# Graph convolution merged into the last recurrent step, on single PSUM banks

### Which function is being tuned?

```python
def _L1_gnn_ref(x, adj, mask, weight, w_ih, w_hh, b_ih, b_hh):
    A = (adj != 0).astype(x.dtype)
    h = x
    for l in range(weight.shape[0]):          # 5 steps
        m = jnp.einsum('bnd,de->bne', h, weight[l])
        agg = jnp.einsum('bij,bid->bjd', A, m)
        h = _gru_cell(agg, h, w_ih, w_hh, b_ih, b_hh)
    return h * mask[..., None]

def _L2_gnn_ref(X, adj, W, b):
    adj_hat = adj + jnp.eye(N, dtype=adj.dtype)
    d = jnp.sum(adj_hat, axis=-1) ** (-0.5)
    adj_norm = d[..., :, None] * adj_hat * d[..., None, :]
    H = jnp.matmul(adj_norm, X)
    out = jnp.einsum('bnf,of->bno', H, W) + b
    return jax.nn.relu(out)

...
h = jnp.maximum(_layernorm(x, axis=-1), 0.0)
x = x + _L1_gnn_ref(h, adj, nodemask, ...)
h = jnp.maximum(_layernorm(x, axis=-1), 0.0)
x = x + _L2_gnn_ref(h, adj, L2_gnn_W, L2_gnn_b)
```

### Which lines change?

The convolution's segment starts in tick 16 * 4 + 5 = 69, five ticks behind the start of the last recurrent step (64), instead of in tick 80. Its banks change with that, since the gate products hold 0 to 3: the adjacency is transposed into bank 6, the aggregate goes to bank 7, the projection to bank 5, and the transposed states of the last step all to bank 4. Each of these is now one bank, so its writer waits for the reader of the group just before (`g` in place of `g - 1`). The adjacency is loaded from memory into `edges`, which has room for every group, once the neighbour sum of the group in step 3 is made. In the stream of TensorE the projection comes ahead of the aggregation and the transposes; in VectorE's `to_x` comes first, `constant_rows` later, and `add_self` one tick earlier. The first keys and queries of the last layer use bank 4.

```diff
--- before.py
+++ after.py
@@ -23,6 +23,7 @@
 VALUES_FROM = 5
 KQ = LOW + HEADS
 UNITS = NG * HEADS
+CONV = NG * (STEPS - 1) + 5
 
 ROW_K = 2 * GW
 TICKS = range(-HEADS - 1, UNITS + HEADS)
@@ -50,7 +51,8 @@
 def sweep(*segments, ring=2):
 
     n, spans, start = NG, [], 0
-    for blocks, stages in segments:
+    for blocks, stages, *begin in segments:
+        start = begin[0] if begin else start
         spans.append((start, start + int(blocks * n), stages))
         start += int(blocks * n)
     lead = max([0] + [o for _, _, stages in spans for o, _ in stages])
@@ -60,7 +62,7 @@
             for o, stage in stages:
                 t = i + o
                 if begin <= t < end:
-                    stage((t - begin) % n, t % ring, (t - begin) // n)
+                    stage((t - begin) % n, (t - begin) % ring, (t - begin) // n)
 
 
 def build(nc, x_in, adj_in, mask_in, w0_in, b0_in, a_in, ab_in, gw_in, wih_in, whh_in, bih_in, bhh_in,
@@ -261,6 +263,10 @@
             n = t - VALUES_FROM + HEADS
             return (n // HEADS, n % HEADS) if 0 <= n < UNITS else None
 
+        def kq_bank(g):
+
+            return 5 - g % 2 if g else 4
+
         @block.sync
         def _(sp):
             for g in range(2):
@@ -283,11 +289,10 @@
 
             sweep((1, [(4, by_pairs(load_x)), (2, load_adj)]), ring=4)
 
-            sp.wait_ge(c_glo, NG * (STEPS - 1) + 10)
-
             def load_adj2(g, b, _):
-                back(sp, d_T, g - 1)
-                sp.dma_start(adj4[:, b], adj_dram[:, g]).then_inc(d_ld[b], 16)
+                sp.wait_ge(c_g, NG * (STEPS - 2) + g + 1)
+                back(sp, d_ld[b], (g - b) * 8)
+                sp.dma_start(edges[:, g], adj_dram[:, g]).then_inc(d_ld[b], 16)
 
             sweep((1, [(0, load_adj2)]))
 
@@ -380,7 +385,7 @@
                 t = hT_all[:, g].rearrange("p (j e) -> p j e", e=P)
                 pool.tensor_tensor(t, t, bcast(b2row[:, :]), ALU.add).then_inc(d_t1, 1)
 
-            sweep((STEPS, [(0, h_minus_n)]), (1, [(-4, add_b2), (2, ln_pow(D_PH))]), (3 / NG, [(2, ln_pow(E_PH))]))
+            sweep((STEPS, [(0, h_minus_n)]), (1, [(-4, add_b2), (2, ln_pow(D_PH))], CONV), (3 / NG, [(2, ln_pow(E_PH))]))
             pool.wait_ge(d_HT, NG)
 
             def shift(u):
@@ -609,7 +614,7 @@
                 for j in range(GW):
                     o = g * GW + j
                     m = maskT[:, bass.ds(o, 1)]
-                    last = dve.scalar_tensor_tensor(x_all[:, g, j], ps[:, 4 + b, j * P:(j + 1) * P], m,
+                    last = dve.scalar_tensor_tensor(x_all[:, g, j], ps[:, 4, j * P:(j + 1) * P], m,
                                                     x_all[:, g, j], ALU.mult, ALU.add)
                 last.then_inc(c_x2, 1)
 
@@ -618,7 +623,7 @@
 
                 dve.wait_ge(d_T, g + 1)
                 back(dve, d_HT, g - 1)
-                dve.tensor_tensor(adjTd_s[:, b], ps[:, 6 + b].rearrange("p (j e) -> p j e", e=P), bcast(ident[:, :]),
+                dve.tensor_tensor(adjTd_s[:, b], ps[:, 6].rearrange("p (j e) -> p j e", e=P), bcast(ident[:, :]),
                                   ALU.add).then_inc(d_adjT, 1)
 
             def relu_add(g, b, _):
@@ -637,9 +642,9 @@
                 dve.tensor_tensor(MK[g].rearrange("p (j e) -> p j e", e=P), along(ident[:, 0:GW]),
                                   along(ident[:, GW:2 * GW]), ALU.add).then_inc(e_c, 1)
 
-            sweep((STEPS, [(1, split_h), (0, candidate), (-1, new_state), (1, low_g), (-3, to_x)]),
-                  (1, [(-3, constant_rows), (2, ln_stats(D_PH, lambda g, b: dve.wait_ge(c_x2, g + 1))), (-5, relu_add), (0, add_self),
-                       (1, ln_shift(D_PH, True))]),
+            sweep((STEPS, [(-3, to_x), (1, split_h), (0, candidate), (-1, new_state), (1, low_g)]),
+                  (1, [(-12, constant_rows), (2, ln_stats(D_PH, lambda g, b: dve.wait_ge(c_x2, g + 1))), (-5, relu_add), (1, add_self),
+                       (1, ln_shift(D_PH, True))], CONV),
                   (3 / NG, [(2, ln_stats(E_PH, lambda g, b: dve.wait_ge(d_x3, g + 1))), (1, ln_shift(E_PH))]))
 
 
@@ -684,13 +689,13 @@
 
                 b = g % 2
                 dve.wait_ge(e_hi, g + 1)
-                dve.tensor_tensor(split[:, b, 1], ps[:, 5 - b], split[:, b, 0].bitcast(F32), ALU.subtract).then_inc(e_lo, 1)
+                dve.tensor_tensor(split[:, b, 1], ps[:, kq_bank(g)], split[:, b, 0].bitcast(F32), ALU.subtract).then_inc(e_lo, 1)
 
             def low_kq(g):
 
                 b = g % 2
                 dve.wait_ge(e_kqhi, g + 1)
-                dve.scalar_tensor_tensor(kq_lo[b], ps[0:KQ, 5 - b], ckq[0:KQ, 0:1], kq_hi[b].bitcast(F32), ALU.add,
+                dve.scalar_tensor_tensor(kq_lo[b], ps[0:KQ, kq_bank(g)], ckq[0:KQ, 0:1], kq_hi[b].bitcast(F32), ALU.add,
                                          ALU.subtract).then_inc(e_kqlo, 1)
 
             stats_e = ln_stats(E_PH, lambda g, b: dve.wait_ge(d_x3, g + 1))
@@ -851,13 +856,13 @@
 
                 act.wait_ge(d_HT, g + 1)
                 back(act, d_o, g - 1)
-                act.activation(flat(HTd_s[:, b]), ps[:, 2 + b], ACT.Copy).then_inc(d_HTk, 1)
+                act.activation(flat(HTd_s[:, b]), ps[:, 7], ACT.Copy).then_inc(d_HTk, 1)
 
             def scale_o(g, b, _):
 
                 act.wait_ge(d_o, g + 1)
                 for j in range(GW):
-                    last = act.activation(hT_all[:, g, j * P:(j + 1) * P], ps[:, b, j * P:(j + 1) * P], ACT.Copy,
+                    last = act.activation(hT_all[:, g, j * P:(j + 1) * P], ps[:, 5, j * P:(j + 1) * P], ACT.Copy,
                                           scale=deg[:, g, j:j + 1])
                 last.then_inc(d_t, 1)
 
@@ -873,7 +878,7 @@
                     last.then_inc(ln_h, 1)
 
             sweep((STEPS, [(1, high_h), (-2, keep_nat), (0, reset), (-3, keep_g), (1, high_g), (0, candidate_and_update)]),
-                  (1, [(-2, keep_HT), (0, ln_apply(D_PH, hd_s, lambda t: back(act, d_HT, t - NG * D_PH - 1), True)), (-3, scale_o)]),
+                  (1, [(-2, keep_HT), (0, ln_apply(D_PH, hd_s, lambda t: back(act, d_HT, t - NG * D_PH - 1), True)), (-3, scale_o)], CONV),
                   (3 / NG, [(0, lambda g, b, _: apply_e(g, range(GW)))]))
 
 
@@ -918,7 +923,7 @@
                 back(act, e_Vk, (g - 1) * HEADS)
                 if g < 2:
                     act.wait_ge(e_c, 2)
-                act.activation(split[:, b, 0], ps[:, 5 - b], ACT.Copy).then_inc(e_hi, 1)
+                act.activation(split[:, b, 0], ps[:, kq_bank(g)], ACT.Copy).then_inc(e_hi, 1)
 
             def high_kq(g):
 
@@ -926,7 +931,7 @@
                 act.wait_ge(e_kq, g + 1)
                 if g >= 2:
                     act.wait_ge(e_rows[b], g // 2 * 160)
-                act.activation(kq_hi[b], ps[0:KQ, 5 - b], ACT.Identity, bias=ckq[0:KQ, 0:1]).then_inc(e_kqhi, 1)
+                act.activation(kq_hi[b], ps[0:KQ, kq_bank(g)], ACT.Identity, bias=ckq[0:KQ, 0:1]).then_inc(e_kqhi, 1)
 
             for t in TICKS:
                 g, h = divmod(t, HEADS)
@@ -1074,9 +1079,10 @@
                     back(pe, c_nat, t - 1)
                 else:
                     pe.wait_ge(c_nat, NG * (STEPS - 1))
-                    back(pe, c_x2, g - 1)
-                for j in range(GW):
-                    last = pe.transpose(ps[:, 4 + b, j * P:(j + 1) * P], hT_all[:, g, j * P:(j + 1) * P], ident[:, :])
+                    back(pe, c_x2, g)
+                bank = 4 + b if l < STEPS - 1 else 4
+                for j in range(GW):
+                    last = pe.transpose(ps[:, bank, j * P:(j + 1) * P], hT_all[:, g, j * P:(j + 1) * P], ident[:, :])
                 last.then_inc(c_T, 1)
 
             def step_trans(g, b, l):
@@ -1105,35 +1111,32 @@
             def d_trans(g, b, _):
 
                 pe.wait_ge(d_ld[b], (g - b) * 8 + 16)
-                back(pe, d_adjT, g - 1)
+                back(pe, d_adjT, g)
                 if isinstance(g, int) and g == 0:
                     pe.wait_ge(c_gk, NG * (STEPS - 1))
                 for j in range(GW):
-                    last = pe.transpose(ps[:, 6 + b, j * P:(j + 1) * P], adj4[:, b, j], ident[:, :])
+                    last = pe.transpose(ps[:, 6, j * P:(j + 1) * P], edges[:, g, j], ident[:, :])
                 last.then_inc(d_T, 1)
 
             def d_agg(g, b, _):
 
                 pe.wait_ge(d_adjT, g + 1)
                 pe.wait_ge(ln_h, NG * D_PH + g + 1)
-                back(pe, d_HTk, g - 1)
-                if isinstance(g, int) and g == 0:
-                    pe.wait_ge(c_t2, NG * STEPS)
-                    pe.wait_ge(c_sz, NG * STEPS)
-                for j in range(GW):
-                    last = pe.matmul(ps[:, 2 + b, j * P:(j + 1) * P], hd_s[:, b, j], adjTd_s[:, b, j], start=True, stop=True)
+                back(pe, d_HTk, g)
+                for j in range(GW):
+                    last = pe.matmul(ps[:, 7, j * P:(j + 1) * P], hd_s[:, b, j], adjTd_s[:, b, j], start=True, stop=True)
```

(14 more changed lines are left out.)

### What did one profiled run look like?

One profiled execution on the slowest core, in us unless ns is written; L12 is line 12 of the kernel. 1 busy time (PEld: TensorE's weight loads), 2 busy tenths in 40 slices (PEclk: granted clock), 3 DMA queues, 4 the chain that ended last, 5 costly groups with the idle time before them and its releaser, 6 DMA issues.

```text
span 997.8 us, 18638 instructions
## 1 busy us (share of the span) xinstructions
PE 904.1 (91%) x5433; PEld 768.0 (77%) x5433; DVE 749.1 (75%) x2717; ACT 782.5 (78%) x1581; POOL 654.1 (66%) x560
## 2 busy tenths in 40 slices
PE   4777689999999999999999878499999999999997
PEld 3667568888888888888888677377777788777896
DVE  4798866666666666666689999488888788888885
ACT  3799787777777777777766579499989898898996
POOL 2477535655555656565666657388878888888896
PEclk9999999999999999999999979799999999999999
DMA  7240000000000000000000022000000100000000
GB/s 201 69 131 25 1 1 1 1 1 1 1 1 1 2 1 1 1 1 1 1 1 22 22 68 82 14 14 25 26 26 25 46 26 25 25 25 26 26 25 22
DMA packets 48139, 25.36 MB, mean 25 GB/s; under 512 B 2852, under 2 KB 47607, under 8 KB 48039
## 3 DMA queue, kind: packets, MB, share of 16 engines
q1 hardware_dynamic: 46768, 23.44, 8.3%
q10 hardware_dynamic: 1078, 0.53, 0.2%
q0 software_dynamic: 192, 0.20, 0.1%
HBM read 18.92 MB, written 4.19 MB: 23 GB/s over the span
## 4 chain that ended last, share of the span: by engine, by line
PE 46%; POOL 24%; ACT 10%; DVE 9%; issue 9%; SPq 1%; DMA 1%; POOLq 0%; DVEq 0%; ACTq 0%
POOL edges L396 11%; PE ps L1047 11%; PE ps L1049 11%; PE ps L1048 11%; POOL gT_all L389 6%; PE ps L1100 6%; POOL edges L389 5%; ACT work L733 3%; PE ps L1079 3%; DVE bn L426 2%; ACT hT_all L860 1%; ACT work L779 1%; POOL work L403 1%; DMA hT_all<-in_L_gnn_fc_w 1%; PE ps L1169 1%
## 5 line engine op out<-in xcount | busy, mean ns | idle before, releaser
L371 POOL TENSOR_TENSOR work<-hT_all,work 128x512 f32<-128x512 f32 x80 | 120.6, 1508 | 181.4 <-ACT work L825 181.4
L1047 PE MATMUL ps<-split,gru_w 128*128 128x512 f32 x480 | 197.4, 411 | 1.4 <-DVE split L574 1.4
L1049 PE MATMUL ps<-split,gru_w 128*128 128x512 f32 x480 | 190.1, 396 | 0.0
L1048 PE MATMUL ps<-split,gru_w 128*128 128x512 f32 x480 | 190.0, 396 | 0.0
L1169 PE MATMUL ps<-hT_all,edges 128*128 128x128 f32 x1024 | 141.1, 281 | 11.4 <-ACT edges L895 11.3
L1169 PEld LDWEIGHTS ps<-hT_all,edges 128*128 128x128 f32 x1024 | 125.4, 191 | 22.7 <-ACT edges L895 20.2
L396 POOL TENSOR_TENSOR edges<-edges,small 128x512 f32<-128x512 f32 x128 | 134.4, 1050 | 10.8 <-DVE small L654 10.8
L375 POOL TENSOR_TENSOR work<-work 128x512 f32<-128x512 f32 x80 | 129.1, 1614 | 6.3
L597 DVE SCALAR_TENSOR_TENSOR work<-ps,gate_b,work 128x512 f32<-128x512 f32 x80 | 60.0, 751 | 78.7 <-ACT work L817 78.5
L349 POOL TENSOR_TENSOR rstd<-ve,half 128x4 f32<-128x4 f32 x64 | 66.4, 1038 | 78.7 <-DVE ve L436 59.9
L649 DVE TENSOR_REDUCE small<-edges 128x4 f32<-128x512 f32 x128 | 86.8, 678 | 41.3 <-ACT edges L889 41.0
(11 more groups left out here) (166 smaller groups left out, 2275.5 us busy)
## 6 DMA issues: line engine op xcount, KB each, us to landing
gT_all<-in_adj SPq DMA_DIRECT2D x32, 256.0 KB, 2.9
x_all<-in_x SPq DMA_DIRECT2D x16, 256.0 KB, 3.3
work<-in_adj SPq DMA_DIRECT2D x16, 256.0 KB, 2.8
out_x<-x_all SPq DMA_DIRECT2D x16, 256.0 KB, 2.6
gru_w<-split SPq DMA_DIRECT2D x64, 4.0 KB
gru_w<-gru_w SPq DMA_DIRECT2D x64, 4.0 KB
hT_all<-in_L_gnn_fp_w ACTq DMA_DIRECT2D x1, 512.0 KB, 8.2
hT_all<-in_L_gnn_fc_w SPq DMA_DIRECT2D x1, 512.0 KB, 8.3
```

The costliest lines, as they stand in the source:

```text
L371: pool.tensor_tensor(flat(diff[:, b]), hT_all[:, g], flat(cand_n[:, b]), ALU.subtract).then_inc(c_d, 1)
L1047: pe.matmul(ps[:, bank], hi, split[:, b, src], start=start, stop=False)
L1048: pe.matmul(ps[:, bank], lo, split[:, b, src], start=False, stop=False)
L1049: return pe.matmul(ps[:, bank], hi, split[:, b, src + 1], start=False, stop=stop)
```

### How fast was the old version?

| | before |
|---|---|
| median of 3 runs | 1001.3 us (999.58 to 1002.59) |
| profiled execution, its own time | 999.65 us |
| its span in the trace | 997.8 us |
| TensorE matmul busy | 904.1 us (91%) |
| VectorE busy | 749.1 us (75%) |
| ScalarE busy | 782.5 us (78%) |
| GpSimd busy | 654.1 us (66%) |
| mean granted clock of TensorE | 0.981 |

### What was predicted before the run?

The prediction took a per-tick loop of TensorE and ScalarE through the single-bank projection as the bound: losses of 22 and 14 us, less 5 to 8 saved, net about +29, put at +32 for the clock: 1033 us, range 1016 to 1053.

### Did it help?

The kernel now needs 6.9% more time.

| | before | after |
|---|---|---|
| median | 1000.44 us (998.89 to 1002.59, 4 runs) | 1069.1 us (1067.92 to 1071.13, 4 runs) |
| ratio, 95% interval | | 1.0692 (1.0672 to 1.0712) |
| span of the profiled execution | 997.8 us | 1069.3 us |
| TensorE matmul, VectorE busy | 904.1, 749.1 us | 935.0, 757.4 us |
| ScalarE, GpSimd busy | 782.5, 654.1 us | 782.1, 651.4 us |

The change makes the kernel 6.9% slower, by 68.7 us. ScalarE and GpSimd are as busy as before and VectorE 8 us more, so the time is mostly waiting; TensorE's 31 us more go with a lower clock.

What follows compares the result with a forecast made beforehand.

Steps and rivals of the forecast that it cites:

- The loop: Merged ticks holding projections 1 to 8: projection waits for ScalarE's scaling, 10.5 us a tick against 7.7, a 22 us loss.
- The clock: TensorE's granted clock, 0.80 before where it had pauses, may fall in the new pauses: net +29 us raised to +32.
- The ticks behind the last gates: Seven more ticks after the last gate products: the loop stays, 5.0 us instead of 3.0, costing 14 us.
- The gain by merging: Eleven overlapping ticks: VectorE's work only adds up, 7.0 us a tick against 7.7 apart, at best about 8 us won.
- The ticks ahead of the loop: Early merged ticks, before the projection loop: some 5 to 8 us saved.
- The other side: Merged ticks: ScalarE and TensorE slip past each other, ticks run at VectorE's 7.0 us, kernel 993 us; chance of faster 0.07.

### Why the direction was right and the size was wrong

The main cause: a wait that closes a loop. In the change the projection of the graph convolution has one PSUM bank, so TensorE projects group g only when ScalarE has scaled the projection of g-1 out of that bank, and ScalarE does that last in the same tick, while its next tick waits for TensorE. With the projection moved one tick later, and nothing else, the changed kernel took 1015.4 us and not 1069.1: 53.7 of the 68.7 us hang on this wait. With the single banks kept and the merging taken out it still took 1065.8 us, so the merging is not the main cause. What is left with the late projection, 16.9 us over the kernel before (998.6 us in that series of runs), is 11.9 us of single banks and 5.0 us of merging.

**The loop.** The prediction named this loop, put the merged tick at 10.5 us from the sum of its links at the full clock, and forecast slower. That step held. The timeline shows TensorE idle 3.54 us before each steady projection, released by the scaling. With the pauses filled by products whose results nobody reads, so that the clock stayed at 0.98, the tick measured 10.8 us on average and 11.0 in the steady part.

**The clock: mis-sized.** The prediction allowed 3 us for the lower clock, beside a net 29. The granted clock was 0.78 in the eight merged ticks and 0.66 behind them. The merged tick became 12.7 us on average, so that against 7.7 us before the change, 4.7 for a recurrent tick and 3.0 for one of the convolution, the eight cost 8 x 5.0 = 40 us, where 22 were forecast. Filling the pauses gave 14.8 us of them back. So the step that failed is the price of the clock, 3 us for the whole kernel where it was 14.8 in these eight ticks alone. A pause costs twice: projection, aggregation and transposes stand right behind it and run at 1.2 GHz (2.05 us for eight matmuls that take 1.06 us at 2.4), and they are links of the same loop. The Trainium skill, TensorE: Matmul & The Clock Gate, Part 1, says that the clock falls to the lower of two levels when the array has idled; by that rule, the trace agrees: 0.78 with the pauses, 0.98 with them filled.

**The ticks behind the last gates: mis-sized.** The prediction took 5.0 us each, a loop of projection, aggregation, copy, layer norm and scaling. From projection to projection they measured 8.4 us in the first four, and 7.5 on average over seven: 7 x 4.5 = 31 us over the 3.0 us of before, where 14 were forecast. A part of the loop was missed, and its links on TensorE ran at the low clock. The timeline of the changed kernel:

```profile
665.83 2.05 PE L1135 MATMUL ps<-W2T,work 128*128 128x128 f32 x8 [1.02 <-ACT hT_all L865]
...
667.67 1.91 PE L1127 MATMUL ps<-gT_all,work 128*128 128x128 f32 x8
...
669.38 1.06 PE L1118 MATMUL ps<-ident,edges 128*128 128x128 f32 x4
...
670.47 0.69 DVE L626 TENSOR_TENSOR gT_all<-ps,ident 128x512 f32<-128x512 f32 x1 [2.58 <-PE ps L1118]
...
671.47 1.65 ACT L738 ACTIVATE work<-x_all,nmr,small 128x128 f32<-128x128 f32 x4 [1.25 <-DVE nmr L453]
...
673.02 1.10 ACT L865 ACTIVATE hT_all<-ps,deg 128x128 f32<-128x128 f32 x4
```

The way back to ScalarE leads through the adjacency transposes (L1118) and VectorE: the layer norm's shift (L453) stands behind the addition of the identity (L626) in VectorE's stream, and the transposes stand behind projection and aggregation in TensorE's. So the loop also holds the transposes, 1.06 us, and VectorE's 1.0 us from 670.47 to 671.47, while the copy lies beside it, and TensorE's three links in it run at half speed. The next projection started at 674.27 us, 8.44 us behind this one. Opening the one wait opened most of this: with the projection a tick later the stretch behind the last gates fell from 60.6 to 42.3 us. How the excess over 5.0 us splits between the missed links and the clock was not measured, since no run filled the pauses there: in the kernel with filled pauses the clock behind the last gates was 0.64 and the stretch took 59.7 us.

**The gain by merging: wrong.** The prediction had VectorE's work simply add up, to 7.0 us a tick, and 8 us to be won at best. With the loop opened VectorE does set the pace of the merged kernel, busy for 64.2 of 67.5 us, but at 8.7 us a steady tick, more than the 7.7 us of the two stages apart. Merging alone, measured between two kernels that both have single banks and the late projection, costs 5.0 us (1015.4 against 1010.5 us). In the traces two tiny operations of VectorE stretch from 0.17 and 0.15 to 1.14 and 0.65 us, 1.5 us a tick, and each ends with a large GpSimd operation that now runs beside it. That these 1.5 us are the reason for the missing gain is read from the timeline; no run took them away. What merging would bring with two banks each was not run either. The ticks ahead of the loop, where 5 to 8 us were to be saved, went at 7.6 us, and by the balance of the terms (40 + 31 - 68.5) saved some 3 us.

**The single banks beyond the loop.** With no merging and the late projection the kernel was still 11.9 us over the one before (ratio 1.0107). The projection's remaining waits for the scaling, 18.5 us in 14, are seen; how they make up the 11.9 us was not taken apart.

The other side, ScalarE and TensorE slipping past each other for a kernel of 993 us, did not come about: with the loop closed there is nothing to slip, and with it open VectorE's 8.7 us a tick leave no gain.

### What carries over to other kernels?

When a buffer goes from two to one, write down in which tick each side of its handshake runs. If writer and reader meet within one tick, and either engine's next tick hangs on the other, the tick becomes the sum of both engines' work; moving the writer one tick later, one number here, gave back 53.7 of 68.7 us. Where the loop leaves TensorE idle, as here for 3.5 of 13.5 us, price its links in the loop at the low clock. And before stages are merged on an engine that is already 87% busy, look which of its small operations will come to lie beside large ones of GpSimd, since here they lasted until these ended.

### What did the runs show of the hardware?

- Work added in a pause made the kernel faster: 112 products of 128x512 in the pauses of eight ticks raised the granted clock there from 0.78 to 0.98 and took 14.8 us off these ticks (the kernel's time fell from 1069.1 to 1050.9 us).
- A VectorE operation of 128x4 elements, a `tensor_scalar`, took 1.14 us beside a GpSimd operation of 128x512 and 0.17 us alone, and ended with the GpSimd operation to 0.02 us. The Trainium skill, SBUF — State Buffer, section Who interferes with whom, says that VectorE and GpSimd share one pair of ports, held by one of them for a whole instruction, and counts `tensor_scalar` among the operations that may need it. By that rule, the trace agrees: 1.14 us in place of 0.17. A `tensor_tensor` of the same size took 0.65 us beside a GpSimd operation of 128x512, but only 0.15 us beside one of 128x4 that lasted 1.0 us: the large operations are the ones to look for.
